# First attention layer of a four-layer graph network: adjacency tiles as the moving operand, rows of x split ahead of the projection, and a ring of 8 instead of 16 in the expert layer

## The chip, the cores and the metric

The kernel runs on one core of a Trainium2 chip. The metric is the device time of one execution in microseconds (us); it is the median of several runs. Engines are called by the profile's names: PE (TensorE, matmuls), PEld (its weight loads), DVE (VectorE), ACT (ScalarE), POOL (GpSimd), SP (SyncE). SPq, ACTq and POOLq are the instructions with which these issue transfers (DMA).

## The reference, cut to what matters

x has 4096 rows of 128 float32 values, adj is a 4096 x 4096 int32 matrix of zeros and ones (about two ones in a row).

```python
x = x + _L0_gnn_ref(_layernorm(x), adj, Wq, Wk, Wv, a)        # layer 1: attention, the one that is changed
x = x + _L0_ffn_ref(_layernorm(x)[None], ln_w, ln_b, W, b)[0] # layer 2: 30 steps of a small network
x = x + _L1_gnn_ref(_layernorm(x), adj, a1)                   # layer 3: attention again
x = x + _L1_ffn_ref(_layernorm(x)[None], gate_w, ...)[0]      # layer 4: 16 experts, the best 2 of each row

def _L0_gnn_ref(query, adj, Wq, Wk, Wv, a):
    q, k, v = query @ Wq.T, query @ Wk.T, query @ Wv.T
    scores = leaky_relu(concatenate([q, k], axis=1) @ a.T)    # one number for each row
    scores = where(adj == 0, -1000.0, scores)                 # 4096 x 4096
    return softmax(scores, axis=-1) @ v
```

In layer 1 a row's score is the same for all its columns, so its softmax has only two values: one for the connected columns, one for the others. The result of a row is therefore `al * (sum of v over connected columns) + be * (sum of v over all columns)`, and al and be follow from the row's score and its count of connections. The kernels compute exactly this: the product of the 0/1 matrix with v, in three bfloat16 parts whose sum is v to float32 precision, and a count.

## The kernel before, in words

**Tiling of layer 1.** The 4096 rows are 32 blocks of 128, in 8 row groups of 4 blocks (GB). The host lays adj out in 128 tiles of 512 KB: tile (g, c) holds, for row group g, the columns of the two blocks 2c and 2c+1. SP brings the tiles into 6 staging slots (NS = 6): for tile n it first waits until ACT and DVE are both done with tile n-6. ACT turns each tile into an int8 mask (L255, kept for layer 3). DVE turns it into a bfloat16 0/1 tile `conn` with two buffers (NCONN = 2, L385), so its n-th waits until PE is done with tile n-2. PE multiplies: eight matmuls a tile, the 0/1 block stationary, 385 columns of `split` (three parts of v and a column of ones) moving (L316), into four PSUM banks, with the other four for the next row group.

**Ahead of the tiles.** SP issues x as one transfer, then eight small weight transfers, then the tiles. DVE waits for the weights, folds those of layer 2 (L343 to L349), takes the statistics of all 32 blocks of x (L353, L356), the reciprocal root (L102 to L107) and normalises (L361). For each of 8 groups PE turns the blocks (L292), ACT copies (L243), PE multiplies with the weights (L304), ACT copies the first part (L249), DVE forms the other two (L370 to L375). Only when all eight are done does the first `conn` tile start.

**Around the tiles.** After row group 0 PE makes 32 matmuls with ones for the total of v (L324). When a row group is summed, DVE adds up its three parts from PSUM (L400), computes al and be in small chained steps, one to three of them behind each `conn` tile (`finish`), adds to X with `scalar_tensor_tensor` (L442), and takes the statistics for layer 2 (`measure`, L449).

**Layer 4's last stage** handles 80 tiles of 128 rows. SP loads tile t into slot t mod RING (L1525) after the scatter of tile t-RING out of that slot has landed (L1523). PE turns it (L1555), multiplies (L1560), turns the hidden values (L1568) and multiplies again (L1576), each step of one tile behind a step of the next ones, so that the last product of tile t stands behind the turning of tile t+3. ACT scales the result (L1620) and POOL scatters it to DRAM (L1533). RING is 16.

The order on each engine is that of the code; no scheduler moves anything, and the engines meet in semaphores alone.

Of the kernel before, what the change touches and what calls it, by code (L numbers as in the profile page):

```python
# [16 lines left out]
ALU = mybir.AluOpType  # L17
# [9 lines left out]
P = 128  # L27
# [82 lines left out]
def network(nc, x, adj_t, wq, wk, wv, a0, ln_w, ln_b, wf, bf, a1, gate_w, gate_b, w1, w2, w3, out):  # L110
    with ExitStack() as ctx:
# [41 lines left out]
        split = view(work, 0, [NB, VW], BF16, 2)  # L153
        stage_at = (NB * VW * 2 + 63) // 64 * 64
# [3 lines left out]
        conn = sb("conn", [P, NCONN, JT, GR], BF16)  # L158

        xln = view(mask, 6 * NB * GR, [NB, D], F32, 4)  # L160
        xT = view(mask, 7 * NB * GR, [NB, D], F32, 4)
        rest = view(mask, 5 * NB * GR, [2, GB, D], F32, 4)
        w_in = view(mask, 4 * NB * GR, [8, D], F32, 4)
        sums = view(work, stage_at + NS * JT * GR * 4, [GB, D], F32, 4)
        sm = ctx.enter_context(nc.sbuf_tensor("small", [P, 12, 2, GB], F32))

        with ExitStack() as c1:
# [3 lines left out]
            x_in = sem1("x_in")  # L171
# [9 lines left out]
            xT_psum = sem1("xT_psum")  # L181
            xT_ready = sem1("xT_ready")
            weights_psum = sem1("weights_psum")
            weights_ready = sem1("weights_ready")
            val_psum = sem1("val_psum")
            part1 = sem1("part1")
            split_ready = sem1("split_ready")
            total_psum = sem1("total_psum")
            sums_free = sem1("sums_free")
            ffn_folded = sem1("ffn_folded")  # L190
# [6 lines left out]
            PARTS = (2, 3, 3, 2, 1, 1, 1, 3, 1, 1, 1, 2, 4, 4)  # L197
            FINISH = sum(PARTS)
            cnt, sc, sc2, mx, ncnt, w1c, w0c, al, be = (sm[:, i // 2, i % 2, :] for i in range(9))
            ind, t1, t2, ex = (sm[:, 6 + i, :, :] for i in range(4))  # L200

            def mask_at(g, c):
                return mask_v[:, bass.ds(g, 1), c * JT:(c + 1) * JT, :].rearrange("p o j i -> p (o j) i")
# [5 lines left out]
            @block.sync  # L209
            def _(sp):  # L210
                sp.dma_start(X[:, :, :], x.rearrange("(b p) d -> p b d", p=P)).then_inc(x_in, 16)
                for dst, src in ((wq_s, wq), (wk_s, wk), (wv_s, wv), (wf_s, wf),
                                 (lnw_s, ln_w.partition_broadcast(P)),
                                 (lnb_s, ln_b.partition_broadcast(P)),
                                 (a_col[:, 0:2], a0),
                                 (a_col[:, 2:3], bf.rearrange("(p o) -> p o", o=1))):
                    sp.dma_start(dst, src).then_inc(weights_in, 16)
                for n in range(NG * NT):
                    if n >= NS:
                        sp.wait_ge(mask_done, n - NS + 1)  # L220
                        sp.wait_ge(conn_ready, n - NS + 1)
                    sp.dma_start(stage[:, n % NS, :, :], adj_t[n // NT, n % NT, :, :].rearrange(
                        "p (j i) -> p j i", j=JT)).then_inc(landed[n % NS], 16)
# [7 lines left out]

            @block.scalar
            def _(act):

                act.wait_ge(weights_psum, 1)
                act.activation(wst[:, 0:D], ps[:, 7, 0:D], ACT.Copy).then_inc(weights_ready, 1)
                act.activation(wst[:, D:D + 1], ps[:, 6, 0:1], ACT.Copy).then_inc(weights_ready, 1)
                act.wait_ge(weights_psum, 2)
                act.activation(wz[:, :], ps[:, 5, 128:256], ACT.Copy).then_inc(weights_ready, 1)
                act.activation(c_nat[:, :], ps[:, 5, 256:384], ACT.Copy).then_inc(weights_ready, 1)  # L240
                for g in range(NG):
                    act.wait_ge(xT_psum, g + 1)
                    act.activation(xT[:, g * GB:(g + 1) * GB, :],  # L243
                                   ps[:, g % 2, :].rearrange("p (b d) -> p b d", b=GB),
# [1481 lines left out]
```

## Time and profile before

| | us |
|---|---|
| median of 3 runs (1360.03 to 1361.88) | 1360.65 |
| the profiled execution | 1361.09 |
| its span, first to last instruction | 1359.3 |
| layer 1 within the span | 0 to 247.6 |
| layer 4's last stage, loads to last scatter | 1183 to 1327 |
| PE busy / DVE busy / ACT busy in the span | 1004.4 / 1039.3 / 777.4 |

The profile is of one execution. Positions are microseconds from the start of its span. A group of instructions is a source line on an engine; the tile names behind it are those of the program (`work` and `mask` are two large regions that hold different things in different stages; in layer 1 `mask` also holds the normalised x and the weights until the mask tiles of the last row groups overwrite them). The granted clock, PEclk, is a share of full speed: 1.00 is 2.4 GHz, 0.50 is 1.2 GHz.

### The profile page before, as it was taken

How to read it: one execution, taken by the hardware profiler on the slowest of the kernel's cores; microseconds unless marked ns; L12 is line 12 of the kernel's file. 1: busy time of each engine (PE TensorE's matmuls, PEld its weight loads, DVE VectorE, ACT ScalarE, POOL GpSimd, SP SyncE). 2: the span in 40 equal slices, each digit the busy share in tenths (PEclk: the TensorE clock that was granted, in tenths of full speed). 3: DMA queues.
4: the chain of work that ended last, by engine and by line, in shares of the span. 5: the costliest groups of instructions: out<-in, count | busy, mean ns of one | idle time of the engine just before them, and what ended most of it. 6: DMA issues, size and time to landing. Idle time of an engine off the chain costs nothing. (4 is left out here: it accounts for less than half of the span.)

```text
span 1359.3 us, 23473 instructions
## 1 busy us (share of the span) xinstructions
PE 1004.4 (74%) x5701; PEld 701.1 (52%) x5701; DVE 1039.3 (76%) x4227; ACT 777.4 (57%) x1299; POOL 457.7 (34%) x406
## 2 busy tenths in 40 slices
PE   1699999367777777777777658999999450199990
PEld 1455555256666666666666555444444250066660
DVE  5758777989999999999999955888879690044443
ACT  1567777367777777777777515655475120055550
POOL 0000000375555565555555300000000067455550
PEclk9899999589999999999999959999999655599995
DMA  5289998799999000000000040000000341132216
GB/s 166 88 318 385 382 380 336 132 208 203 206 201 180 0 0 0 0 0 0 0 0 0 0 124 2 1 0 0 0 0 1 106 123 51 43 80 74 75 47 185
DMA packets 137690, 139.28 MB, mean 102 GB/s; under 512 B 7733, under 2 KB 117113, under 8 KB 137632
## 3 DMA queue, kind: packets, MB, share of 16 engines
q1 hardware_dynamic: 124576, 125.91, 34.6%
q0 software_dynamic: 4608, 8.47, 1.8%
q10 hardware_dynamic: 8448, 4.20, 1.1%
q8 instruction: 27, 0.44, 0.1%
q14 instruction: 31, 0.25, 0.1%
HBM read 85.43 MB, written 54.17 MB: 103 GB/s over the span
## 5 line engine op out<-in xcount | busy, mean ns | idle before, releaser
L614 POOL TENSOR_TENSOR work<-work 128x512 f32<-128x512 f32 x240 | 302.7, 1272 | 207.1 <-ACT work L571 202.5
L655 DVE SCALAR_TENSOR_TENSOR work<-ps,work 128x128 f32<-128x128 f32 x928 | 282.4, 342 | 0.2 <-issue 0.2
L541 PE MATMUL ps<-ident,work 128*128 128x128 f32 x960 | 153.7, 290 | 154.9 <-ACT work L580 150.9
L549 PE MATMUL ps<-wz,work 128*128 128x128 f32 x1920 | 246.5, 281 | 3.5 <-DVE X L671 2.2
L549 PEld LDWEIGHTS ps<-wz,work 128*128 128x128 f32 x1920 | 232.9, 195 | 7.3 <-issue 2.5
L1001 PE MATMUL ps<-work 128*128 128x512 f32 x512 | 223.3, 596 | 3.8 <-DVE work L1075 3.8
L680 DVE BATCH_NORM_STATS2 ps<-work 128x6 f32<-128x128 f32 x960 | 216.3, 287 | 3.7 <-ACT work L580 3.6
L571 ACT ACTIVATE work<-work 128x512 f32<-128x512 f32 x240 | 150.8, 630 | 103.5 <-DVE work L655 82.6
L541 PEld LDWEIGHTS ps<-ident,work 128*128 128x128 f32 x960 | 102.8, 143 | 199.7 <-ACT work L580 116.4
L1075 DVE SCALAR_TENSOR_TENSOR work<-work,FF 128x1024 f32<-128x1024 f32 x128 | 162.4, 1281 | 33.4 <-PE ps L1001 26.0
L316 PE MATMUL ps<-work,conn 128*128 128x385 bf16 x1024 | 174.5, 330 | 7.2 <-DVE conn L385 5.6
L961 ACT ACTIVATE work<-mask 128x1024 bf16<-128x1024 int8 x128 | 130.8, 1053 | 54.0 <-DVE work L1075 53.0
L1001 PEld LDWEIGHTS ps<-work 128*128 128x128 f32 x512 | 97.0, 191 | 122.2 <-issue 118.4
L580 ACT ACTIVATE work<-work 128x512 f32<-128x512 f32 x240 | 147.0, 630 | 22.5 <-POOL work L614 22.5
L255 ACT ACTIVATE mask<-work 128x1024 int8<-128x1024 int32 x128 | 131.9, 1053 | 35.4 <-DMA work<-in_adj_dram 35.2
L316 PEld LDWEIGHTS ps<-work,conn 128*128 128x128 bf16 x1024 | 98.2, 98 | 83.4 <-DVE conn L385 9.2
L1638 DVE TENSOR_TENSOR mask<-mask,ps 128x256 f32<-128x256 f32 x80 | 33.7, 422 | 139.3 <-ACT mask L1613 138.3
L587 ACT ACTIVATE work<-ps 128x512 f32<-128x512 f32 x240 | 128.3, 585 | 0.2
L385 DVE TENSOR_SCALAR conn<-work 128x1024 bf16<-128x1024 int32 x128 | 88.3, 691 | 49.0 <-PE ps L316 48.1
L1533 POOL DMA_INDIRECT y_d<-work x80 | 78.6, 983 | 73.5 <-ACT work L1620 43.8
L1318 POOL IOTA mask<- 128x16 f32 x1 | 0.2, 151 | 303.9 <-POOLq L1104 303.9
L1560 PE MATMUL ps<-mask 128*128 x160 | 87.1, 626 | 0.1
(221 smaller groups left out, 1026.5 us busy)
## 6 DMA issues: line engine op xcount, KB each, us to landing
work<-in_adj_dram SPq DMA_DIRECT2D x128, 512.0 KB, 5.6
xs_d<-work SPq DMA_DIRECT2D x36, 1040.0 KB, 17.0
work<-xs_d SPq DMA_DIRECT2D x80, 65.0 KB, 1.8
mask<-in_L_ffn_w_dram SPq DMA_DIRECT2D x2, 2048.0 KB, 12.6
mask<-y_d ACTq DMA_DIRECT2D x16, 256.0 KB, 5.4
x_d<-X SPq DMA_DIRECT2D x1, 2048.0 KB, 9.0
h_d<-work SPq DMA_DIRECT2D x1, 2048.0 KB, 8.7
out_dram<-X SPq DMA_DIRECT2D x8, 256.0 KB, 5.1
```

The source lines that it names most:

```text
L255: act.activation(mask_at(g, c), stage[:, n % NS, :, :], ACT.Sign).then_inc(mask_done, 1)
L316: last = pe.matmul(ps[:, 4 * h + b, 0:VW], conn[:, c % NCONN, j, b * P:(b + 1) * P], split[:, c * JT + j, :], start=(c + j == 0), stop=(c ...
L541: last = pe.transpose(ps[:, 4 + g % 2, b * P:(b + 1) * P], sN[:, g % 4, b, :], ident[:, :])
L549: last = pe.matmul(ps[:, g % 4, b * D:(b + 1) * D], sT[:, g % 4, b, :], wz[:, :], start=True, stop=True)
L571: act.activation(tN[:, g % 2, :, :], hN[:, rows(g), :], ACT.Tanh, scale=1.0 / UP).then_inc(t_ready, 1)
L580: act.activation(sN[:, g % 4, :, :], hN[:, rows(g), :], ACT.Silu, scale=1.0 / UP).then_inc(s_ready, 1)
L614: pool.tensor_tensor(hN[:, rows(g), :], hN[:, rows(g), :], tN[:, g % 2, :, :], ALU.add).then_inc(g_ready, 1)
L655: ins = dve.scalar_tensor_tensor(hN[:, g * GB + b, :], ps[:, g % 4, b * D:(b + 1) * D], y, c100, ALU.mult, ALU.add)
L680: dve.bn_stats(fst[:, p // 2, (p % 2) * PB + c, :], sN[:, g % 4, b, :]).then_inc(stats, 1)
L961: act.activation(m_bf[:, k % SLOTS, :, :], mask_v[:, s * SUP:(s + 1) * SUP, j, :], ACT.Relu).then_inc(m_ready, 1)
L1001: last = pe.matmul(ps[:, 2 * (s % 2) + h, :], hB[:, j, :], pairs[:, k % SLOTS, h * GR:(h + 1) * GR], start=(j == 0), stop=(j == NB - 1))
L1075: dve.scalar_tensor_tensor(pairs[:, k % SLOTS, :], a_bc[:, s % 2, :, :].rearrange("p h i -> p (h i)"), gamma[:, j:j + 1], m_bf[:, k % SLOT ...
```

## The change

In layer 1:
- The operands change places. The stationary operand is a block of one of three bfloat16 parts of the normalised x itself (no longer of v), the moving operand is a row of the 0/1 tile, 512 columns wide. A tile is six matmuls instead of eight. What comes out is transposed, in one PSUM bank: feature by row.
- The projection with the weights moves behind the sum: ACT copies the summed bank (`take_group`), PE multiplies it in float32 with the weights, four matmuls for each row group (`product`). The count of connections rides in the place of feature 127, which the weights make up for (the last column of Wv is subtracted from the others).
- The scores come from two DVE instructions a group (`scores`), the total from seven additions on POOL, a DVE reduction and two small matmuls.
- ACT issues x in two halves and then the weights; SP issues the adjacency once both halves have landed.
- The two first row groups are taken together: tile order (0,0), (1,0), (0,1), (1,1), ... for the first 32 tiles. For each four of them one group of x is prepared: DVE normalises, forms the rest and the third part; ACT forms parts one and two between its mask tiles. After the first four tiles DVE takes the statistics of the second half of x.
- `finish` and `measure` are spread over tile positions given by a table (`CLOSE`, `AT`), later than before.

In layer 4's last stage RING goes from 16 to 8.

```diff
@@ layer 1, SP @@
-                sp.dma_start(X[:, :, :], x.rearrange("(b p) d -> p b d", p=P)).then_inc(x_in, 16)
-                for dst, src in ((wq_s, wq), (wk_s, wk), (wv_s, wv), (wf_s, wf),
...
-                for n in range(NG * NT):
+                for h in range(2):
+                    sp.wait_ge(x_in[h], 16)
+                for n, (g, c) in enumerate(TILES0):
                     if n >= NS:
                         sp.wait_ge(mask_done, n - NS + 1)
                         sp.wait_ge(conn_ready, n - NS + 1)
@@ layer 1, ACT (the x and weight transfers are issued here, ahead of this) @@
+                def first_part(g):
+                    blocks = slice(g * GB, (g + 1) * GB)
+                    act.wait_ge(xln_ready, g + 1)
+                    act.activation(parts[:, 0, blocks, 0:ONE], xln[:, blocks, 0:ONE], ACT.Copy).then_inc(part1, 1)
+
+                def second_part(g):
+                    blocks = slice(g * GB, (g + 1) * GB)
+                    act.wait_ge(rest_ready, g + 1)
+                    act.activation(parts[:, 1, blocks, 0:ONE], rest[:, g % 2, :, 0:ONE], ACT.Copy).then_inc(part2, 1)
...
+                for g in range(NG + 1):
+                    if g < NG:
+                        first_part(g)
+                    if g >= 1:
+                        second_part(g - 1)
+                        if g < NG:
+                            for n in range(4 * g - 4, 4 * g):
+                                sign(n)
+                for n in range(4 * NG - 4, NG * NT):
+                    g, c = TILES0[n]
+                    sign(n)
+                    if (g, c) == (1, PREP_AT):
+                        take_weights()
+                    if g == 2 and c == SUM_AT + 2:
+                        take_total()
+                    if g == 2 and c in (TAKE_AT - 1, TAKE_AT):
+                        take_group(c - TAKE_AT + 1)
+                    if g >= 3 and c == TAKE_AT:
+                        take_group(g - 1)
...
@@ layer 1, PE @@
+                def tile(n):
+                    g, c = TILES0[n]
+                    if g >= 2 and c == 0:
+
+                        pe.wait_ge(oT_ready, g - 1)
+                    if g == 0 and (c * JT) % GB == 0:
+                        pe.wait_ge(split_ready, c * JT // GB + 1)
+                    pe.wait_ge(conn_ready, n + 1)
+                    for j in range(JT):
+                        for t in range(NPART):
+                            last = pe.matmul(ps[:, g % 2, :], parts[:, t, c * JT + j, :],
+                                             conn[:, n % NCONN, j, :], start=(c + j + t == 0),
+                                             stop=(c == NT - 1 and j == JT - 1 and t == NPART - 1))
+                    last.then_inc(conn_free, 1)
...
+                    for b in range(GB):
+                        last = pe.matmul(vals[g % 2][:, b, 0:D + 1], oT0[:, b * P:(b + 1) * P], wst[:, :],
+                                         start=True, stop=True)
+                    last.then_inc(vals_psum, 1)
...
@@ layer 1, DVE @@
+                def third_part(g):
+                    blocks = slice(g * GB, (g + 1) * GB)
+                    dve.wait_ge(part2, g + 1)
+                    dve.tensor_tensor(parts[:, 2, blocks, 0:ONE], rest[:, g % 2, :, 0:ONE],
+                                      parts[:, 1, blocks, 0:ONE], ALU.subtract).then_inc(split_ready, 1)
...
+                measure_x(0)
+                normalise0(0)
+                normalise0(1)
+                first_rest(0)
+                normalise0(2)
+                first_rest(1)
+                third_part(0)
+                for n in range(4):
+                    connected(n)
+                normalise0(3)
+                third_part(1)
+                measure_x(1)
+                for g in range(2, NG):
+                    if g + 2 < NG:
+                        normalise0(g + 2)
+                    first_rest(g)
+                    third_part(g)
+                    for n in range(4 * g - 4, 4 * g):
+                        connected(n)
...
@@ layer 4, last stage @@
-        RING = 16
+        RING = 8
```

How the instructions stand on DVE ahead of the 0/1 tiles, in the kernel before (L353 to L361 are statistics and normalising, L370 to L375 the parts of one group, L385 the 0/1 tiles; names are tiles of the program):

```order
L353 BN_STATS st<-X 128x6 x32
L356 BN_AGGR mv<-st 128x2 x32
L361 TENSOR_SCALAR mask<-X,mv,col 128x128 x32
L370 COPY col<-ps 128x4
L371 TENSOR_TENSOR mask<-ps,work 128x512
L372 CAST work<-mask 128x4x128
L373 TENSOR_TENSOR mask<-mask,work 128x512
L375 CAST work<-mask 128x4x128
L378 MEMSET marks 128x1
L385 TENSOR_SCALAR conn<-work 128x1024 x17
```

The same place on DVE in the changed kernel (L425 and L428 statistics, L436 normalising, L444 the rest after part one, L450 part three, L457 the 0/1 tiles):

```order
L425 BN_STATS st<-X 128x6 x16
L436 TENSOR_SCALAR mask<-X,mv,col 128x128 x8
L444 TENSOR_TENSOR mask<-mask,work 128x4x127
L450 TENSOR_TENSOR work<-mask,work 128x4x127
L457 TENSOR_SCALAR conn<-work 128x1024 x4
L436 TENSOR_SCALAR mask<-X,mv,col 128x128 x4
L425 BN_STATS st<-X 128x6 x16
L428 BN_AGGR mv<-st 128x2 x16
L444 TENSOR_TENSOR mask<-mask,work 128x4x127
L450 TENSOR_TENSOR work<-mask,work 128x4x127
L457 TENSOR_SCALAR conn<-work 128x1024 x4
```

The 0/1 tiles, which stood behind the whole preparation, now stand between its pieces: four tiles, then the second half's statistics, then a group's preparation ahead of each further four.

ACT at the beginning of the changed kernel (L277 part one, L282 part two, L287 the mask tiles, L291 to L296 copies of the prepared weights, L309 the copy of a summed bank); before, L243 and L249 eight times, and then mask tiles alone up to the first L259:

```order
L287 ACTIVATE mask<-work 128x1024 x4
L277 ACTIVATE work<-mask 128x4x127
L282 ACTIVATE work<-mask 128x4x127
L287 ACTIVATE mask<-work 128x1024 x4
L282 ACTIVATE work<-mask 128x4x127
L287 ACTIVATE mask<-work 128x1024 x2
L291 ACTIVATE wst<-ps 128x128
L296 ACTIVATE mask<-ps 128x128
L287 ACTIVATE mask<-work 128x1024 x5
L309 ACTIVATE work<-ps 128x512
```

Part two of each group now stands behind four mask tiles, and the first copy of a summed bank behind five.

## Rows read from the trace of the kernel before

**Rows 1.** By stretch: PE, PEld, DVE, ACT, POOL us (count), PEclk, DMA share, GB/s

```profile
20.00:56.00 36.00, 15.48 (x97) 13.10 (x98) 34.55 (x135) 12.26 (x20) 0.00 (x0) 0.93 0.05 21
56.00:239.00 183.00, 179.70 (x1056) 101.20 (x1056) 127.78 (x373) 129.15 (x132) 0.00 (x0) 0.99 0.93 351
```

**Rows 2.** Instructions in order of time, the first 60 us: start, length, engine, line

```profile
0.88 0.87 SPq L211 DMA_DIRECT2D X<-in_x_dram  x1
16.90 6.28 DVE L353 BATCH_NORM_STATS2 st<-X 128x6 f32<-128x128 f32 x32
27.93 8.29 DVE L361 TENSOR_SCALAR mask<-X,mv,col 128x128 f32<-128x128 f32 x32
37.38 0.69 DVE L373 TENSOR_TENSOR mask<-mask,work 128x512 f32<-128x512 f32 x1
55.94 20.25 PE L316 MATMUL ps<-work,conn 128*128 128x385 bf16 x107 [4.04 <-DVE conn L385]
```

**Rows 3.** DMA issues of the first 260 us: engine, count, size, median us to landing

```profile
X<-in_x_dram SPq DMA_DIRECT2D x1, 0.5 KB, 10.2
```

**Rows 4.** Instructions in order of time, DVE, two tiles in the steady part

```profile
67.94 0.69 DVE L385 TENSOR_SCALAR conn<-work 128x1024 bf16<-128x1024 int32 x1 [0.62 <-PE ps L316]
69.25 0.69 DVE L385 TENSOR_SCALAR conn<-work 128x1024 bf16<-128x1024 int32 x1 [0.62 <-PE ps L316]
```

**Rows 5.** The 8th adjacency transfer issued, and ACT's mask tile that awaited it

```profile
56.48 0.33 SPq L222 DMA_DIRECT2D work<-in_adj_dram  x1
60.59 1.06 ACT L255 ACTIVATE mask<-work 128x1024 int8<-128x1024 int32 x1 [0.33 <-DMA work<-in_adj_dram]
```

**Rows 6.** PE, ACT preparing a group; PE by stretch: busy, clock, DMA share, GB/s

```profile
34.16 1.16 PE L304 MATMUL ps<-wst,mask 128*128 128x129 f32 x8 [0.32 <-ACT mask L243]
33.52 0.59 ACT L243 ACTIVATE mask<-ps 128x512 f32<-128x512 f32 x1
40.00:42.00 2.00, 1.25 (x12) 1.00 0.00 0
56.00:58.00 2.00, 2.00 (x7) 0.50 0.47 145
242.00:244.00 2.00, 0.00 (x0) 0.52 0.00 0
```

**Rows 7.** DVE in order of time; between the two, four additions to X

```profile
213.04 0.69 DVE L385 TENSOR_SCALAR conn<-work 128x1024 bf16<-128x1024 int32 x1 [0.47 <-PE ps L316]
214.70 0.69 DVE L385 TENSOR_SCALAR conn<-work 128x1024 bf16<-128x1024 int32 x1
```

**Rows 8.** The end of layer 1, in order of time

```profile
235.72 3.18 PE L316 MATMUL ps<-work,conn 128*128 128x385 bf16 x18
246.69 0.87 DVE L449 BATCH_NORM_STATS2 st<-X 128x6 f32<-128x128 f32 x4
```

**Rows 9.** Layer 4's last stage: one tile's turning three steps on, its scatter, a load's landing

```profile
1235.16 0.27 PE L1555 MATMUL ps<-ident,work 128*128 128x128 f32 x1
1238.13 0.98 POOL L1533 DMA_INDIRECT y_d<-work  x1 [0.65 <-issue]
work<-xs_d SPq DMA_DIRECT2D x74, 65.0 KB, 1.8
```

**Rows 10.** Scatters, each with the load 16 tiles on: one regular, two late

```profile
1248.29 0.98 POOL L1533 DMA_INDIRECT y_d<-work  x1 [0.66 <-issue]
1251.26 0.33 SPq L1525 DMA_DIRECT2D work<-xs_d  x1
1211.08 0.98 POOL L1533 DMA_INDIRECT y_d<-work  x1 [0.69 <-issue]
1215.77 0.33 SPq L1525 DMA_DIRECT2D work<-xs_d  x1
1261.72 0.98 POOL L1533 DMA_INDIRECT y_d<-work  x1 [0.70 <-ACT work L1620]
1266.58 0.33 SPq L1525 DMA_DIRECT2D work<-xs_d  x1
```

More of the change, by code:

```diff
@@ L307, in _ @@
-                pe.wait_ge(split_ready, NG)
-                def group(g, h):
-                    pe.wait_ge(sums_free, g + 1)
-                    for c in range(NT):
-                        pe.wait_ge(conn_ready, g * NT + c + 1)
-                        for j in range(JT):
-                            for b in range(GB):
-                                last = pe.matmul(ps[:, 4 * h + b, 0:VW], conn[:, c % NCONN, j, b * P:(b + 1) * P],
-                                                 split[:, c * JT + j, :], start=(c + j == 0),
-                                                 stop=(c == NT - 1 and j == JT - 1))
-                        last.then_inc(conn_free, 1)
@@ L321, in _ @@
-                group(0, 0)
-                for b in range(NB):
-                    last = pe.matmul(ps[:, 7, 0:VW], ones_bf[:, :], split[:, b, :],
-                                     start=(b == 0), stop=(b == NB - 1))
-                last.then_inc(total_psum, 1)
-                group(1, 1)
-                for gg in range(1, NG // 2):
-                    for h in range(2):
-                        group(2 * gg + h, h)
+                def tile(n):
+                    g, c = TILES0[n]
+                    if g >= 2 and c == 0:
[9 more added lines that the diff above has]
+                    last.then_inc(conn_free, 1)
@@ L332, in _ @@
+                product(NG - 1)
             @block.vector
@@ L358, in _ @@
[L358 to L365 removed]
+                ch.add(dve.memset(parts[:, 0, :, ONE], 1.0))
@@ new lines, in _ @@
+                normalise0(3)
[8 more added lines that the diff above has]
+                        connected(n)
+                for n in range(4 * NG - 4, NG * NT):
+                    g, c = TILES0[n]
+                    connected(n)
+                    if (g, c) == (0, PREP_AT):
+                        fold()
+                    if g == 2 and c == SUM_AT - 1:
+                        reduce_acc()
+                    if 2 <= g <= 5 and c in (0, 2):
+                        scores(2 * (g - 2) + c // 2)
+                    if g >= 2:
+                        for k, at in closing(g, c):
+                            for i in AT.get(at, ()):
+                                finish(k, i)
+                            if at == NT - 1 and k >= 1:
+                                measure(k - 1)
```

347 lines of the change are left out of this document (192 added, 155 removed).

## The prediction, made before the changed kernel had been run

> **What bounds the kernel now.** I read the busy time by stretch first, then the instructions in order of time. In the stretch of the adjacency tiles, 56 to 239, PE is busy 179.7 of 183.0 us while ACT, DVE and the transfers have room; in the 36 us before it DVE is busy 34.6 and no tile is multiplied [rows 1]. So layer 1 is a preparation of 56 us that DVE sets, and then a stream that PE sets, at 69.25 - 67.94 = 1.31 us a tile [rows 4]. The first tile starts at 55.94 [rows 2]; if what stands before it lay beside the stream, some 35 us would go. The last matmul ends at 235.72 + 3.18 = 238.9, and layer 1 ends 8.7 later, at 246.69 + 0.87 = 247.56 [rows 8]. The question is where the changed kernel's last matmul ends.
>
> **The pace of a tile.** 1.313 us for eight matmuls is 164.1 ns each, 385 columns at 2.4 GHz (160.4) and 3.7 more. Six matmuls of 512 columns with the same 3.7 are 6 x 217.0 = 1.302 us. The trace has no such matmul; at no overhead it is 1.28, at twice it 1.32. I take 1.302. Over 128 tiles transposing the operands alone gives 1.4 us back, no more.
>
> **The start.** x was issued at 0.88 and landed 10.2 later [rows 2, 3], at 11.1. Half of the 10.2 would be 6.0, all of it 11.1; since a part of it is latency that no half saves, I take 7.0 for the first half. Statistics and root took 27.93 - 16.90 = 11.0 us for 32 blocks [rows 2]; half of the blocks takes 5.5 if everything halves, but the root is ten short chained steps that do not; I take 6.5. Twelve blocks normalised at 8.29/32 = 0.26, three subtractions at 0.69 [rows 2], and a 0/1 tile at 0.69 [rows 4] end at 7.0 + 6.4 + 3.1 + 2.1 + 0.7 = 19.4. PE's first tiles run at the lower clock, as they did at 56 (clock 0.50 [rows 6]): two of 2.56 us, to 24.5. DVE's fourth 0/1 tile waits for the first two, having only two buffers, and is done at 25.3. Then DVE has, in a row ahead of its fifth tile: four blocks normalised 1.0, a subtraction 0.7, the second half's statistics 6.5, four blocks 1.0, a subtraction 0.7, a wait for ACT's copy of 0.59 [rows 6] with its two semaphores 0.75, a subtraction 0.7, the tile 0.7: 12.05 us, to 37.4. PE, done with tile 3 at 27.1, idles 10 us.
>
> **The loop that closes.** From here each four tiles need one group of x prepared. Part three of group g on DVE waits for part two on ACT, and that stands behind the mask tiles up to 4g-1. Mask tile 4g-1 needs its transfer, the transfer needs the slot of tile 4g-7 (six slots), and SP issues it when DVE has made the 0/1 tile 4g-7, the second one of the batch before. So one turn of the loop is: issue 0.1, landing 4.1 (the 8th transfer, issued 56.48 right behind another, was awaited until 60.59 [rows 5]), mask tile 1.06 [rows 5], ACT part one 0.5 and part two 0.6 [rows 6], subtraction 0.7, two 0/1 tiles 1.3: 8.4 us with semaphores, for four tiles that PE multiplies in 5.2. Nothing else of the loop is as long: DVE's own work in it is 1.0 + 0.7 + 0.75 + 0.7 + 2.8 = 6.0, ACT's 5.4, the data 5.2. Bounds: 6.0 if a transfer lands in 1.7 instead of 4.1, 9.9 if it takes 1.5 longer than in [rows 5] because more of them share the engines (my estimate of the worst). The fifth and sixth 0/1 tiles are done at 38.0; the first turn is set by DVE, because tiles 4 and 5 run at the lower clock after the idle: 9.6, to 47.6. Four turns of 8.4 follow, to 81.2. PE's tile 27 ends near 85.7, where a stream fed from 19.4 on would have ended it at 19.4 + 2.6 + 28 x 1.302 = 58.5.
>
> **The weights and the first copy.** Behind the 29th tile DVE folds the weights (ten small steps, 2.3) and PE turns them (1.3); tiles 28 to 30 and the spread row end at 91.8. ACT was blocked meanwhile behind its copies of the weights, until 92.2. It then has mask tiles 30 to 34 (five at about 0.96) before the copy of the first summed bank, 0.6, and PE's tile 32 waits for this copy: 97.7. PE idles from 93.1. The clock had fallen within 3.2 us of idleness after the last matmul (0.52 in 242 to 244 [rows 6]), so I count it down once more: two tiles at double time, +2.6.
>
> **The stream behind it.** 96 tiles x 1.302 = 125.0. Seven products: four float32 matmuls took 1.16 [rows 6], so 1.25 each with the change of weights, 8.75; before, 32 matmuls with ones (5.3 us) stood there instead, and they are gone. Total and its spreading 0.6. DVE: a 0/1 tile with four additions takes 1.66 [rows 7], 0.35 over the pace, twice in a row, and now `measure` (0.87 [rows 8]) stands behind the second, so each closing group is 1.5 late with some 0.5 of slack: 1.0, as it was before. New are sixteen instructions for the scores at 0.69 and 0.6, two pairs in each of four groups; three of them fall on closing groups and cost some 0.7 to 1 each. In all 8.0 (bounds 4 and 12, the slack counted twice or not at all). The last matmul ends at 97.7 + 2.6 + 125.0 + 8.75 + 0.6 + 8.0 = 242.65. The tail: ACT's copy 0.85, the last product 1.3, and before's chain from the count on, 6.4, against reductions that fall away: 8.7, as before. Layer 1 ends at 251.4, 3.8 later than before.
>
> **The ring.** A load waits until the scatter out of its slot has landed: 1251.26 - 1248.29 = 2.97 us after the scatter began [rows 10]. Its data lands 1.8 later, and from a tile's turning to its scatter are three steps and 1238.13 - 1235.16 = 2.97 [rows 9]; I take 3.06, the same over the stage's first tile. With 8 slots, 8 steps must hold 2.97 + 1.8 + 0.1 + 3.06 + 3 steps: a step can be 1.59 us. PE needs 1.68 (1261.72 - 1248.29 are eight steps [rows 10]). So regular tiles fit, with 5 x 1.68 - 7.93 = 0.47 us to spare, where 16 slots had 13.9. But six times in the stage a load came late, 3.85 to 4.86 after its scatter (1215.77 - 1211.08 = 4.69 is the first, 1266.58 - 1261.72 = 4.86 the largest [rows 10]). Above the regular 2.97 each is now a stall of what exceeds 0.47: 1.3 + 0.6 + 1.1 + 1.4 + 1.1 + 0.4 = 6 us. Bounds 0 (the lateness falls away with the shorter ring) and 14 (landings of 2.3 as well).
>
> **Sum.** 1361.09 + 3.8 + 6 = 1370.9 for the profiled execution; that is 0.44 above the median of the runs shown, so 1370.5 there. Nothing else of the kernel is touched.
>
> **Rivals.** (1) Two overlaps work: transfers land so quickly that the start runs at DVE's pace, 6.0 a turn, and the ring stays covered. Then four turns give 4 x 2.4 = 9.6 us back (the first is DVE's anyway), tile 32's wait stays, and the ring costs nothing: 1361.1 + 3.8 - 9.6 - 0.4 = 1355. For it: a single transfer with idle engines beside it can be quick; against it: rows 5 are such a case, nothing else was in flight. It decides from a landing of 2.6 down, where the attention layer's part turns to a gain. (2) The stream is fed from 19.4 on, all preparation hidden: 19.4 + 2.6 + 166.7 + 9.4 + 8 = 206 for the last matmul, 33 earlier: 1328. Against it stands the order on DVE itself, 12 us with no 0/1 tile. (3) The clock falls in each of the start's gaps of 3 us: every batch then begins with two tiles at double time, DVE waits for its buffers and a turn is 9.7: +6.5, and the ring costs 10 rather than 6: 1381. For it the clock's fall at 242; against it that the preparation before kept 1.00 with PE busy 1.25 of 2.00 us [rows 6], as full as here. The Trainium skill (TensorE: Matmul & The Clock Gate, "HAM oscillation — how this bites in real kernels") says that bursts of matmuls parted by waits for transfers can each begin at the lower clock. By that rule rival 3 is the outcome; the trace's preparation stage, 1.00 at 62% busy, does not agree with it. (4) The losses cancel the 1.4 and what I count too dear: no change.
>
> **How the numbers follow.** Forecast 0.50 (own range 1364 to 1378), rival 1 0.19, rival 2 0.06, rival 3 0.15, rival 4 0.10. The range, 1350 to 1383, holds all but rival 2 and the ends of 1 and 3. A measurement of this kernel tells about 0.2%, 2.7 us, from no change. Faster: rivals 1 and 2 and a little of the forecast's edge, 0.26; same 0.10; slower 0.64.
>
> **What would show it.** Right: DVE's first 0/1 tile near 19, its fifth near 37; batches of four 8 to 9 us apart, ACT idle for the adjacency transfer ahead of each batch's last mask tiles; PE idle 4 to 5 us ahead of tile 32, awaiting ACT's copy; the last matmul near 243; in layer 4's last stage PE waiting for xs_d transfers a few times, a step still 1.67 else. Wrong: batches 6 us apart (rival 1), PE without gaps from 20 on (rival 2), clock 0.50 up to 80 (rival 3), or no PE wait on xs_d at all.

## The result, and the profile after

| | before | changed | ratio, 95% interval |
|---|---|---|---|
| median, us | 1361.12 (1360.03 to 1361.88, 4 runs) | 1377.65 (1375.0 to 1382.55, 4 runs) | 1.0126, 1.0097 to 1.0156 |
| the profiled execution, us | 1361.09 | 1382.55 | |
| its span, us | 1359.3 | 1380.8 | |

The changed kernel is 16.5 us slower in the medians. The direction and the range (1350 to 1383) held, the own range of the forecast (1364 to 1378) by its edge; the forecast itself, 1370.5, was 7 us short. The profiled execution of the changed kernel is the slowest of its four, 4.9 above their median; the readings below are of it, and the experiments say what of them is one execution's own.

**Where the 21.5 us between the two profiled executions lie.** Two places hold nearly all of them, about half each. The first is layer 1's end, marked by the first instruction of layer 2 on POOL, in the kernel before:

```profile
248.07 1.83 POOL L606 MEMSET work<- 128x2080 f32 x1 [246.53 <-POOLq L167]
```

and in the changed kernel (start, length, engine, line):

```profile
258.86 1.83 POOL L716 MEMSET work<- 128x2080 f32 x1 [165.89 <-POOLq L172]
```

That is 10.8. What stands between keeps this distance: layer 4's last stage issues its first load at 1193.86 where it was near 1183. There the scatters of the kernel before run from

```profile
L1533 POOL DMA_INDIRECT y_d<-work x80: 982/982/995, 1194.0 to 1326.5; - x80
```

(durations in ns, first and last start in us), 132.5 us for 79 steps, and those of the changed kernel

```profile
L1643 POOL DMA_INDIRECT y_d<-work x80: 982/982/994, 1205.0 to 1348.0; - x80
```

143.0, which is 10.5 more. What follows the last scatter is 32.8 in both.

**Layer 1 by stretch**, in the changed kernel (columns as in [rows 1], of which these are the counterparts):

```profile
20.00:56.00 36.00, 21.15 (x76) 8.12 (x75) 22.93 (x79) 19.93 (x24) 0.00 (x0) 0.85 0.53 195
56.00:239.00 183.00, 160.79 (x714) 72.60 (x713) 123.14 (x332) 115.65 (x130) 10.67 (x7) 0.94 0.85 306
```

DVE, which was busy for 34.6 of the first 36 us, is now busy for 22.9, and the transfers move 195 GB/s where they moved 21: the preparation does lie beside the stream. But PE, busy for 179.7 of 183 us before, is busy for 160.8 now. The overlap has turned a stream without gaps into one with 22 us of them, at a clock of 0.94 instead of 0.99.

The 0/1 tiles on DVE show the gaps. In order of time (tiles 0, 4, 8, 12, 16 and 24, each the first of its row):

```profile
19.02 0.69 DVE L457 TENSOR_SCALAR conn<-work 128x1024 bf16<-128x1024 int32 x1
37.16 0.69 DVE L457 TENSOR_SCALAR conn<-work 128x1024 bf16<-128x1024 int32 x1
46.42 1.29 DVE L457 TENSOR_SCALAR conn<-work 128x1024 bf16<-128x1024 int32 x2
54.32 1.29 DVE L457 TENSOR_SCALAR conn<-work 128x1024 bf16<-128x1024 int32 x2
63.31 1.29 DVE L457 TENSOR_SCALAR conn<-work 128x1024 bf16<-128x1024 int32 x2
81.66 2.36 DVE L457 TENSOR_SCALAR conn<-work 128x1024 bf16<-128x1024 int32 x2
```

The first tile starts at 19.0, the fifth at 37.2, and from the ninth on a batch of four takes 7.9 and 9.0, and two further ones 18.3 together: 8.8 a batch on average, where PE can multiply four tiles in 5.2. ACT shows what the batches wait for (the mask tile before the last of a batch, and part two, which follows on the last and on part one):

```profile
50.34 1.06 ACT L287 ACTIVATE mask<-work 128x1024 int8<-128x1024 int32 x1 [1.73 <-DMA work<-in_adj_dram]
53.07 0.61 ACT L282 ACTIVATE work<-mask 128x508 bf16<-128x508 f32 x1
```

ACT stands idle for the adjacency transfer, forms parts one and two only then, and DVE's next pair follows at 54.32. This is the loop as predicted.

**Layer 4's last stage.** PE's waits for the loads of xs_d in the changed kernel (total, times, longest):

```profile
PE ps L1665 <- DMA work<-xs_d: 76.3, 6, 72.3
```

The longest is the wait for the stage's first load, and the second load has one too; four remain. One of them, with PE's turnings (L1665) and the scatter (tile 23) out of the slot that the late tile (31) loads into:

```profile
1247.04 0.98 POOL L1643 DMA_INDIRECT y_d<-work  x1 [0.98 <-ACT work L1730]
1250.02 0.33 SPq L1635 DMA_DIRECT2D work<-xs_d  x1
1250.69 0.27 PE L1665 MATMUL ps<-ident,work 128*128 128x128 f32 x1
1253.62 0.33 PE L1665 MATMUL ps<-ident,work 128*128 128x128 f32 x1 [0.98 <-DMA work<-xs_d]
1255.90 0.27 PE L1665 MATMUL ps<-ident,work 128*128 128x128 f32 x1
```

The load was issued 2.98 after the scatter, the regular lag. It took 3.6 us to land instead of 1.8, and PE stood. The step is 2.93 long, the next one another 2.28, and then steps are 1.64 again.

### The profile page after: what moved, and what is told of

The parts are those of the page before. It is cut to its first block and busy times, and to the rows that moved or that the text cites. A ratio compares the mean times of both kernels' runs of the same rounds, so it can differ in the third digit from the quotient of the medians.

```text
span 1380.8 us, 22911 instructions
## 1 busy us (share of the span) xinstructions
PE 1006.5 (73%) x5387; PEld 671.7 (49%) x5387; DVE 1037.7 (75%) x4201; ACT 782.5 (57%) x1312; POOL 467.7 (34%) x413
## 3 DMA queue, kind: packets, MB, share of 16 engines
q1 hardware_dynamic: 122384, 123.42, 34.6%
## 5 line engine op out<-in xcount | busy, mean ns | idle before, releaser
L352 PE MATMUL ps<-conn,work 128*128 128x512 bf16 x768 | 186.4, 402 | 53.8 <-DVE conn L457 49.3
L690 ACT ACTIVATE work<-work 128x512 f32<-128x512 f32 x240 | 147.0, 630 | 22.9 <-POOL work L724 22.8
L287 ACT ACTIVATE mask<-work 128x1024 int8<-128x1024 int32 x128 | 132.6, 1052 | 41.6 <-DMA work<-in_adj_dram 40.7
L352 PEld LDWEIGHTS ps<-conn,work 128*128 128x128 bf16 x768 | 76.5, 102 | 158.9 <-DVE work L450 44.2
L457 DVE TENSOR_SCALAR conn<-work 128x1024 bf16<-128x1024 int32 x128 | 91.5, 723 | 60.9 <-PE ps L352 60.5
```

Source lines behind the costliest of these rows:

```text
L287: act.activation(mask_at(g, c), stage[:, n % NS, :, :], ACT.Sign).then_inc(mask_done, 1)
L352: last = pe.matmul(ps[:, g % 2, :], parts[:, t, c * JT + j, :], conn[:, n % NCONN, j, :], start=(c + j + t == 0), stop=(c == NT - 1 and j ...
L690: act.activation(sN[:, g % 4, :, :], hN[:, rows(g), :], ACT.Silu, scale=1.0 / UP).then_inc(s_ready, 1)
```

## The experiments

Each edit is against the changed kernel, unless it says before. Medians stand with their range and count; each kernel was timed beside the kernel before on the same chip (1360.96, 1361.78 and 1361.06 in the three groups, so differences between runs of different groups are uncertain by this 0.8 as well). Where a layer or stage is read, it is read from the one profiled execution of the run.

**The ring.** First the changed kernel with a longer ring, then the kernel before with the short one.

```diff
-        RING = 8
+        RING = 10
```

> The changed kernel with a ring of 10 slots instead of 8. Theory (a load is issued 2.97 us after the scatter out of its slot, and comes about 1 us late in seven places; 8 slots have 0.47 us to spare, 10 have 0.47 + 2 x 1.68 = 3.8): PE waits for no xs_d load behind the first ones, the first to the last scatter takes 133 us as in the kernel before instead of 143, and the total is 8 to 10 us below the changed kernel, near 1369. Rival (the turns of the loop cost, nine at 8 slots, seven at 10, four at 16): two of five extra turns go, 10.5 x 2/5 = 4 us, total near 1373.5, and the waits for loads stay.

Measured: 1370.43 (1365.27 to 1372.12, 5), ratio 1.0069 (1.0056 to 1.0082). The stage and its waits in this kernel:

```profile
PE ps L1665 <- DMA work<-xs_d: 73.3, 2, 72.6
L1643 POOL DMA_INDIRECT y_d<-work x80: 982/982/994, 1196.7 to 1330.1; - x80
```

No stall on a load is left behind the first two, and the stage takes 133.4 instead of 143.0. Two slots more bring back 9.6 of the 10.5; in the medians it is 7.2, a little under what was expected.

In the kernel before:

```diff
-        RING = 16
+        RING = 8
```

> The kernel before with a ring of 8 instead of 16, nothing else changed. Theory (the ring's cost has nothing to do with layer 1): the last stage takes 143 instead of 132.5 us, total 7 to 10 above the kernel before, 1368 to 1371. Rival (the last stage was slowed by where the shifted layer 1 left it, or by a chance of the profiled run): within 2 us of the kernel before.

Measured: 1373.88 (1372.89 to 1374.33, 4), ratio 1.0097 (1.0082 to 1.0112). Its last stage:

```profile
PE ps L1555 <- DMA work<-xs_d: 75.9, 8, 72.4
L1533 POOL DMA_INDIRECT y_d<-work x80: 982/982/994, 1194.4 to 1338.1; - x80
```

143.7 us for the same steps, 11.2 more than with sixteen slots. The ring alone costs 12.9 us in the medians, more than the 7 to 10 expected, in a kernel whose layer 1 is untouched (its end stands at 248.41). That the short ring costs time by itself is shown. The shares of the loss are not known as well: by this run the ring has 12.9 and layer 1 has 16.5 - 12.9 = 3.6; by the one before it the ring has 7.2 and layer 1 has 1370.43 - 1360.96 = 9.5. The medians are of four and five runs, which spread over 7 us with the changed layer 1, so each share is known to some 3 us, and which of the two is larger stays open.

Whether ten slots cost anything in the kernel before was asked last:

```diff
-        RING = 16
+        RING = 10
```

> The kernel before with a ring of 10 instead of 16. Theory (two slots more than 8 cover the late loads, as in the changed kernel): the first to the last scatter takes 133 us, total within 1.5 us of the kernel before. Rival (each extra turn of the loop costs 1 us or more, three more turns than with 16): 3 us or more above the kernel before.

Measured: 1361.52 (1360.06 to 1363.22, 11), ratio 1.0003 (0.9994 to 1.0012).

```profile
L1533 POOL DMA_INDIRECT y_d<-work x80: 980/982/994, 1192.8 to 1325.4; - x80
```

132.6 us, as with sixteen. Ten slots cover this stage, eight do not. The changed kernel with sixteen slots was not run.

**What comes late, and when.** In the changed kernel seven loads are issued late, 3.7 to 4.1 us after the scatter out of their slot where 2.97 is regular, and they come nine or ten tiles apart: the loads of tiles 14, 24, 33, 43, 53, 63 and 73. Each of the seven, and each recorded landing over 2.6 us, overlaps a transfer of 16 KB on a queue that the profile calls instruction, which no line of the kernel issues. One lies beside the slow load above (from 1250 to 1252 us: packets, MB, share of the engines' time):

```profile
q8 instruction: 1, 0.02, 4.5%
```

In the kernels before with rings of 8 and of 10 the first late load of each such group, and each slow landing, overlaps one as well. But twelve other loads of the changed kernel overlap one and are less late or not late, and no run took these transfers away: that they go together is shown, that the one delays the other is not.

**The loop of the start.** Theory: a batch waits for part two, which stands on ACT behind the mask tiles up to 4g-1, and these for transfers. If part two needs only the mask tiles up to 4g-3, the loop takes its slots two tiles earlier.

```diff
+                LAG = 2
+                signed = 0
                 for g in range(NG + 1):
...
-                            for n in range(4 * g - 4, 4 * g):
+                            for n in range(signed, 4 * g - LAG):
                                 sign(n)
+                            signed = 4 * g - LAG
-                for n in range(4 * NG - 4, NG * NT):
+                for n in range(signed, NG * NT):
```

> The changed kernel; in the first 28 tiles ACT makes the last two mask tiles of each batch of four behind part two of the next group instead of ahead of it. Theory (each batch of four waits for a chain of slot, transfer, last mask tile, part two, part three): batches come 6.0 to 6.5 us apart instead of 8.8, the 29th 0/1 tile 10 to 11 us earlier (near 77 instead of 87.3), total near 1367. Rival (the lower clock after each gap, or DVE waiting for its two buffers, sets the pace): batches stay above 8, total within 3 us of the changed kernel, 1375 to 1378.

Measured: 1371.61 (1368.32 to 1375.36, 6), ratio 1.0083 (1.0068 to 1.0098), 6.0 below the changed kernel where some 10 were expected. Its 0/1 tiles 9, 13, 17, 21 and 25 start at 46.4, 53.8, 62.7, 69.0 and 75.3: batches of 7.3, 9.0, 6.3 and 6.3. The two short ones are those that the theory asks for. The 9.0 lies on a fallen clock: DVE's 0/1 tiles 14 and 15 wait for PE 1.54 and 1.86 us there, and tiles 18 and 19, a batch later, 1.11 and 0.60, which is 1.7 of the difference. PE alone (busy, clock, DMA share, GB/s):

```profile
55.00:59.00 4.00, 4.00 (x13) 0.59 0.97 362
70.00:76.00 6.00, 5.06 (x25) 1.00 0.79 261
```

So the loop's place is right. Once it is shortened the clock shows in the batches.

**The clock.** In the changed kernel too it falls in several of the start's gaps:

```profile
55.00:59.00 4.00, 3.85 (x11) 0.58 0.73 249
72.00:80.00 8.00, 6.32 (x17) 0.57 0.54 196
106.00:110.00 4.00, 3.80 (x11) 0.60 0.86 312
```

Does this set the batches, or only lie in them? To hold the clock, matmuls whose result nothing reads were put behind each tile of the start, with ring 10 (to be compared with ring10):

```diff
+                    filler = 3 if 4 <= n < 28 else {28: 8, 31: 12}.get(n, 0)
+                    for q in range(filler):
+                        pe.matmul(ps[:, 5, :], ones_bf[:, :], parts[:, 0, 0:4, :], start=True, stop=True)
```

> The kernel with the ring of 10, and matmuls that nobody reads on PE in the gaps of the start: three of 512 columns behind each of tiles 4 to 27, eight behind tile 28, twelve behind tile 31. Theory (the batches are set by the chain slot, transfer, mask tile, parts, 8.0 to 8.4 us, and the clock only adds where it falls): the granted clock is 1.00 from 45 us on, batches 7.9 to 8.4 apart, the 29th 0/1 tile near 82, and layer 1 ends 1 to 5 us earlier than in the profiled run of the ring of 10 (252); total 1366 to 1370, with less spread than 1365.3 to 1372.1. Rival (the lower clock is what makes the batches slow): batches fall to 6.5, layer 1 ends 10 earlier, total near 1360. The fillers take 0.65 us a tile, so if PE were the bound the start would be slower.

Measured: 1365.30 (1361.91 to 1366.85, 9), ratio 1.0020 (1.0011 to 1.0030), 5.1 below ring10. The clock is held at 1.00 from 46 us on, as in this stretch (columns of [rows 1]):

```profile
72.00:80.00 8.00, 7.65 (x35) 3.42 (x36) 3.87 (x7) 4.63 (x5) 0.15 (x1) 1.00 0.72 261
```

and the 0/1 tiles 8, 12, 16 and 24 start so:

```profile
46.33 1.29 DVE L460 TENSOR_SCALAR conn<-work 128x1024 bf16<-128x1024 int32 x2
54.55 1.29 DVE L460 TENSOR_SCALAR conn<-work 128x1024 bf16<-128x1024 int32 x2
63.44 1.29 DVE L460 TENSOR_SCALAR conn<-work 128x1024 bf16<-128x1024 int32 x2
79.68 2.36 DVE L460 TENSOR_SCALAR conn<-work 128x1024 bf16<-128x1024 int32 x2
```

8.2, 8.9, and two in 16.2, at full clock: 8.3 a batch on average, where the changed kernel has 8.8. So the loop sets the batches, near the 8.4 of the prediction, the clock adds at most some 0.5 to each, and rival 3 as it was priced (batches of 9.7 by the clock) is refuted. The 29th tile was expected near 82 and starts at 85.96, and layer 1 ends at 251.13 in the profiled execution, 0.8 ahead of ring10's, where 1 to 5 were expected; but ring10's profiled execution is the fastest of its five. So the clock's price, 5 us, rests on the medians. Against the profiled execution of the changed kernel layer 1 is 7.7 shorter, and 1.4 of this is there at the 29th tile: most lies behind the batches, as in the next comparison.

**Identical code, 6.9 us apart.** ring10 and the changed kernel have the same layer 1, and their profiled executions end it at 251.97 and at 258.86. PE at tiles 29 and 30, its clock there, and tile 32 with what follows, ring10:

```profile
91.84 2.75 PE L352 MATMUL ps<-conn,work 128*128 128x512 bf16 x12
93.00:97.00 4.00, 3.11 (x16) 1.00 0.29 115
100.39 7.04 PE L352 MATMUL ps<-conn,work 128*128 128x512 bf16 x24 [4.28 <-ACT work L309]
```

and the changed kernel:

```profile
95.33 5.06 PE L352 MATMUL ps<-conn,work 128*128 128x512 bf16 x12
93.00:97.00 4.00, 3.29 (x12) 0.52 0.36 130
106.20 6.18 PE L352 MATMUL ps<-conn,work 128*128 128x512 bf16 x20 [4.28 <-ACT work L309]
```

The same two tiles take 2.75 at clock 1.00 and 5.06 at half. Of the 5.8 that tile 32 is later, 2.3 is this; 1.2 is there at tile 4, 0.5 more comes up to tile 28, 1.0 in the fold of the weights (below), and 0.8 in the small matmuls behind it, at half clock too. ring10's clock fell about as often in the start (from 46.5, 63.5, 80.5 and 101 us on, besides the long gap), but not at tiles 29 and 30. Why it fell at one place and not at another is not settled.

**The copy of the first bank.** PE waits for 4.3 us ahead of tile 32 for ACT's copy, which stands behind five mask tiles. Here it was put ahead of the last three of them:

```diff
-                    if g == 2 and c in (TAKE_AT - 1, TAKE_AT):
-                        take_group(c - TAKE_AT + 1)
+                    if (g, c) == (1, NT - 1):
+                        take_group(0)
+                    if g == 2 and c == TAKE_AT:
+                        take_group(1)
```

> The changed kernel; ACT copies the first summed bank right behind mask tile 31 instead of behind mask tile 34. Theory (PE's wait of 4.3 us ahead of tile 32 is for the three mask tiles queued ahead of the copy, 2.9 us, and the clock falls in it): the wait is 1.4 or less, and if the clock then stays up 1 to 2 us more are saved; total 3 to 5 below the changed kernel, 1373 to 1375. Rival (transfers or DVE are late next): the wait moves to tiles 34 to 36, total the same within 1.

Measured: 1374.48 (1373.79 to 1377.84, 4), ratio 1.0099 (1.0084 to 1.0113).

```profile
102.29 4.06 PE L354 MATMUL ps<-conn,work 128*128 128x512 bf16 x18 [1.45 <-ACT work L309]
```

The wait falls from 4.28 to 1.45, and the median by 3.2, with ranges that overlap. In the profiled execution layer 1 ends at 253.90, 5.0 earlier than in that of the changed kernel.

**The fold of the weights.** In the trace of the changed kernel the fold's ten small steps last from 88.95 to 93.5, beside seven additions of POOL:

```profile
81.83 11.14 POOL L259 TENSOR_TENSOR mask<-mask 128x512 f32<-128x512 f32 x7 [80.29 <-DVE work L450]
88.95 1.35 DVE L462 TENSOR_TENSOR mask<-mask 128x128 f32<-128x128 f32 x1
90.23 0.28 DVE L463 TENSOR_TENSOR mask<-mask 128x128 f32<-128x128 f32 x1
91.75 1.30 DVE L469 TENSOR_SCALAR mask<-mask 128x128 f32<-128x128 f32 x1
93.71 0.45 PE L360 MATMUL ps<-ident,mask 128*128 128x128 f32 x1 [3.07 <-DVE mask L472]
```

Two of them take 1.3 where their like takes 0.28. In ring10, whose additions on POOL end at 89.92, L469 starts behind that, at 90.04, and takes 0.28. To see whether POOL does it, its additions were put behind the fold (ring 10):

```diff
                 pool.wait_ge(split_ready, NG)
+                pool.wait_ge(weights_folded, 1)
```

> The kernel with the ring of 10, and POOL's seven additions held until DVE has folded the weights; nothing else. Theory (0/1 tiles and folding instructions that meet a POOL addition on the shared data are stretched, 1.35 us where 0.28 is usual, a 0/1 tile up to 1.6 to 1.7): the step from the 29th to the 30th 0/1 tile is 2.7 us as with all together, instead of 5.2, tiles 24 to 28 are 0.69 long, and layer 1 ends 3 to 4 us earlier than with the ring of 10 alone; total near 1367. Rival (the folding is just long, or the additions are missed later: DVE's reduction awaits them near tile 35): no gain, or the loss returns at tile 35.

Measured: 1363.72 (1359.28 to 1366.81, 11), ratio 1.0017 (1.0006 to 1.0028), 6.7 below ring10, whose own range overlaps it; in the profiled executions layer 1 ends 2.8 earlier, at 249.15. The fold and what stands behind it:

```profile
86.14 0.28 DVE L463 TENSOR_TENSOR mask<-mask 128x128 f32<-128x128 f32 x1
88.20 2.36 DVE L458 TENSOR_SCALAR conn<-work 128x1024 bf16<-128x1024 int32 x2
88.44 11.29 POOL L260 TENSOR_TENSOR mask<-mask 128x512 f32<-128x512 f32 x7 [86.91 <-DVE mask L473]
93.84 1.75 DVE L482 TENSOR_TENSOR mask<-mask 128x512 f32<-128x512 f32 x1
```

The fold takes 88.20 - 86.14 = 2.1, near the 2.3 of the prediction; POOL now stretches the 0/1 tiles and the scores behind it instead (L482 1.75, where ring10 has 0.68 for the same line). With POOL out of the way the step is short, and where POOL runs the steps are long, in both kernels: that POOL's additions stretch them is shown. Layer 1's 2.8 is what this is worth in one execution; the 6.7 of the medians is more than expected and not explained.

**The order of the start.** With LAG = 2, and DVE's preparation cut up so that a 0/1 tile stands between its pieces (the second half's statistics in four parts); ACT also makes part two ahead of part one from group 4 on:

```diff
-                for n in range(4):
-                    connected(n)
+                connected(0)
+                connected(1)
                 normalise0(3)
                 third_part(1)
-                measure_x(1)
+                connected(2)
+                first_rest(2)
+                connected(3)
+                half_stats(1, 0, 4)
+                third_part(2)
+                connected(4)
+                half_stats(1, 1, 4)
...
```

> The kernel with the mask tiles two behind, and DVE's first 12 tiles in another order: the statistics of the second half of x are cut up and stand between 0/1 tiles 3 to 9 instead of in one piece of 6.5 us with other work ahead of tile 4; ACT makes part two ahead of part one from group 4 on. Ring still 8. Theory (12 us in which DVE makes no 0/1 tile leave PE idle for 10): tile 4 starts near 26 instead of 37, tile 12 near 44 instead of 54, the 29th tile at 64 to 70 instead of 80 (the run with the mask tiles two behind); total 12 to 15 below that run, near 1358. Rival (ACT, the transfers or the two 0/1 buffers take over at once): less than 5 us.

Measured: 1364.92 (1356.81 to 1369.89, 12), ratio 1.0016 (0.9998 to 1.0033), 7 above what was expected. Tiles 4 and 12 start at 26.66 and 43.85, as expected; the 29th starts at 72.40, expected at 64 to 70. Layer 1 ends at 244.17 in its profiled execution, 3.9 earlier than in the kernel before, so layer 1 itself can gain by the overlap; the short ring (143.1 us for the last stage) eats it. Its twelve runs spread over 13 us.

**All of it together.** Order, LAG = 2, early copy, late additions and ring 10:

> All together: the new order of the start, mask tiles two behind, POOL's additions held until DVE has folded the weights, the first copy right behind mask tile 31, ring of 10. Theory (the parts add up): from 1371.6 (mask tiles two behind) minus 13 (order), 7 (ring), 3 (copy), 3 to 4 (fold without POOL beside it: 2.3 instead of 5.5 us): near 1345, 15 us below the kernel before. Rival (they overlap, since all but the ring shorten the same start): 1352 to 1356.

Measured: 1348.38 (1345.3 to 1348.4, 4), ratio 0.9895 (0.9881 to 0.9909), some 3 above what was expected.

```profile
26.63 0.69 DVE L483 TENSOR_SCALAR conn<-work 128x1024 bf16<-128x1024 int32 x1
71.68 0.69 DVE L483 TENSOR_SCALAR conn<-work 128x1024 bf16<-128x1024 int32 x1 [0.60 <-PE ps L361]
```

Tiles 4 and 28 start at 26.6 and 71.7, where the changed kernel has 37.2 and 87.3. Layer 1 ends at 233.88.

Last, the eight pairs for the scores were also taken from the row groups' beginnings, where three of them meet `finish` and `measure`, to tiles that close nothing:

```diff
+            SCORES_AT = {32: 0, 33: 1, 36: 2, 52: 3, 68: 4, 81: 5, 83: 6, 84: 7}
...
-                    if 2 <= g <= 5 and c in (0, 2):
-                        scores(2 * (g - 2) + c // 2)
+                    if n in SCORES_AT:
+                        scores(SCORES_AT[n])
```

> As the one with all together, and the eight pairs of score instructions moved off the tiles where a row group closes (to tiles 32, 33, 36, 52, 68, 81, 83, 84). Theory (they cost 0.7 to 2.6 us where they meet additions and statistics, 3.9 us between tile 80 and 81): 3 us less than all together, near 1342. Rival (they are hidden by DVE's slack either way): the same within 1.

Measured: 1343.99 (1342.86 to 1345.43, 4), ratio 0.9868 (0.9853 to 0.9882), 4.4 below all_mended. Only 1.4 of it shows in layer 1 of the profiled executions (232.44 against 233.88); another 1.8 lies between layer 1's end and the first scatter of the last stage (944.5 against 946.2), in code that both have alike. In its profiled execution:

```profile
20.00:56.00 36.00, 28.00 (x104) 10.42 (x105) 27.54 (x90) 23.62 (x29) 0.00 (x0) 0.93 0.76 256
56.00:220.00 164.00, 150.56 (x705) 70.17 (x718) 121.51 (x339) 115.11 (x130) 11.15 (x7) 1.00 0.92 336
232.44 1.83 POOL L764 MEMSET work<- 128x2080 f32 x1 [146.55 <-POOLq L172]
```

PE is busy for 28.0 of the first 36 us and the clock stays up from 56 on. This version is 17.8 us faster than the kernel before (1361.78 beside it) and 34 faster than the changed one, with the same idea in layer 1 and a ring of 10.

## Why the prediction came out as it did

**What held.** The start: the first 0/1 tile was forecast to be done at 19.4 and was at 19.71, the fifth at 37.4 and 37.85, the first turn 9.6 and 9.3. The terms held as well as their sum, which takes 6.5 for statistics and root though it writes 6.4: x's first half was there at 7.4 (forecast 7.0), and these took 6.7. The loop: 8.4 a turn, measured 7.9 to 9.5 and 8.0 to 8.9 with the clock held. The pace of a tile, 1.302: rows behind the start show

```profile
191.36 0.70 DVE L457 TENSOR_SCALAR conn<-work 128x1024 bf16<-128x1024 int32 x1 [0.37 <-PE ps L352]
192.66 0.69 DVE L457 TENSOR_SCALAR conn<-work 128x1024 bf16<-128x1024 int32 x1 [0.45 <-PE ps L352]
```

1.30. PE's wait ahead of tile 32: 4.6 forecast, 4.28 measured. From tile 32 to the last matmul 145.0 and 143.9, and 8.7 and 8.2 behind it.

**The ring's term, +6, was mis-sized: 10.5 in the trace of the changed kernel, 11.2 in that of the kernel before with ring 8, and 7.2 and 12.9 in the medians.** The margin was worked out rightly (five steps against 7.93, 0.47 to spare). But the value counted one kind of lateness only, a load that is issued late after its scatter. The trace of the changed kernel has this in seven loads (3.66 to 4.14 after the scatter instead of 2.96) and beside it what was left in the upper bound: landings up to 3.6 us where the median is 1.8. They were in the profile ahead of the prediction, up to 3.3 for the same loads, but the median alone was used. And a stall costs twice: PE's steps of 2.49, 2.93, 2.91 and 2.63 are each followed by one of 2.3; that ACT's and PE's steps, which lie a tile apart, have to close up again is a reading that was not tested. Together these four pairs are 6.6 over the regular 1.68, and some fifteen steps of 1.85 to 2.2 make up the rest.

**Layer 1's term, +3.8, was low in the changed kernel's trace.** There it is 10.8; ring10's profiled execution shows 3.9, but that is the fastest of its five; the medians give 3.6 and 9.5. Tile 32 was forecast at 97.7 and came at 106.20. Of these 8.5 us, 3.2 are there when PE ends tile 27 (88.9 against 85.7); 2.2 is the fold, and 3.1 the lower clock in the small matmuls and in tiles 29 and 30. Three things stand behind the term.
- The fold was put at 2.3 and took 3.5 in ring10 and 4.5 in the changed kernel (88.95 to 93.47); from tile 28 to tile 29, which counts that tile's own stretching, it is 5.2 and 6.2, where pool_late has 2.7. What was missed is that the additions on POOL, which nothing waits for at that point, stand beside DVE's steps. The sum had no term for them. The Trainium skill (SBUF — State Buffer, "SBUF: two separate sides") says that GpSimd shares one pair of ports with a DVE operation that has two SBUF inputs, where the GpSimd operation reads SBUF, or that runs in a two-port mode, and that the one that comes second blocks for the other's whole instruction. The trace agrees as far as it goes: 1.35 us for an operation of 0.28 is about a wait for the rest of one POOL addition, 11.14/7 = 1.6. L469 and the 0/1 tiles, which have one tensor input, were stretched as well, L469 to 1.30; in which mode they ran no row shows.
- The clock was counted down at the first tiles, after DVE's long gap, and at tile 32. It fell six times in the changed kernel, from 31.5, 55.5, 72.5, 93, 107 and 182 us on, so four falls were not in the sum. Rival 3 had the mechanism right and its place wrong, and its 10 for the ring was nearer than the 6 of the forecast: the batches wait for the loop anyway, and most of the loss is at tiles 28 to 33. The Trainium skill (TensorE: Matmul & The Clock Gate, "HAM oscillation — how this bites in real kernels") says that bursts parted by waits for transfers can each begin at the lower clock; by the stretches at 55 and 72 the trace of the changed kernel agrees, where the preparation in [rows 6] had not. The argument from [rows 6], that the clock stays up because it had in the preparation, failed; what sets the two stretches apart no run here shows.
- Against these stood two things counted too dear, 1.1 for the stream and 0.5 for the tail.

**The rivals.** Rival 1 asked for adjacency landings of 2.6 or less. Those issued from 19 to 93 us in the changed kernel:

```profile
DMA to landing us min/median/max: 3.1/3.9/5.4
```

None is so quick, and the batches were 8 to 9. Two things in the working on this rival were wrong. By the prediction's own terms the turn to a gain comes at 4.1 - 3.8/4 = 3.15 and not at 2.6, which the median misses by 0.75. And the transfer of [rows 5] did not stand alone: the one issued at 55.89 was under way until 59.18, and took 3.3 itself. Rival 2 fell by DVE's own order. Rival 4, no change, fell with the ring. Rival 3's 1381 lies nearer to the median and to the profiled execution than the forecast's 1370.5, in part by luck: its 6.5 for the batches did not come, and about as much came by the fold and by the clock behind them. So the sum came out low in both its terms, by 4.5 and by up to 7 in the profiled execution.

## What to carry to other kernels

A ring whose slots just suffice by median times does not suffice: work out the margin with the slowest landing and the latest scatter in the trace, and count each stall with the slow step behind it; here two slots more took the ring's whole cost away. Work moved to an idle engine is not free if it lies beside DVE's short chained steps: put POOL's long additions where nothing waits for DVE. Of an overlap ask for the loop that closes through it (slot, transfer, mask, part, 0/1 tile), since here this loop and no engine's load set the pace of the start: the same preparation, cut into smaller pieces between the tiles and with the mendings above, turned a loss of 16.5 us into a gain of 17.8, and of these 34 us the ring's two slots are 7 to 10.

## What of the hardware was not expected

- Seven 128x512 float32 additions on POOL (1.6 us each) stretch DVE operations beside them from 0.28 to 1.35 and a 128x512 one from 0.68 to 1.75.
- A 65 KB load lands in 1.8 us in the median and in up to 3.6. The slow landings and the late issues of the last stage come nine or ten tiles apart or a multiple of it, each beside a 16 KB transfer on the queue called instruction; that this delays them was not tested.
- Identical code differs by 6.9 us in layer 1 between two executions, a third of it in two tiles that PE ran at 1.2 instead of 2.4 GHz (5.06 against 2.75 us). The kernels with gaps in their matmuls spread more here: the changed one over 7.5 us, start_order over 13, the kernel before over 3.4 in eleven runs.
